# Own buffers for the third activation difference and the last x tile, and another order of VectorE's work, in the first down projection

### Which function is being tuned?

```python
# layer 0, per core: x is [4096, 1024]
xn = layernorm(x)
gate_x, gate_a = sigmoid(block_diag(xn, w_in)), sigmoid(block_diag(xn, w_a))
a = minimum(exp(-gate_a * (softplus(a_param) + 1e-3)), 1 - 1e-5)
normed = xn * gate_x * sqrt(maximum(1 - a * a, 1e-5))
p = maximum(shift(cumprod(a)), 1e-7)        # along the 4096 rows
s = p * cumsum((normed + 1e-7) / p)
h = gelu(xn @ ternary(W1).T + b1)           # [4096, 4096]
x = x + s * silu(h @ ternary(W2).T + b2)    # the down projection, "phase b"
# layer 1: layernorm twice, x @ W_in (z, xs, B, C, dt), scan, W_out,
# then a gated net with int8 weights, and x = x + s * g again
```

### What was edited?

- The third activation difference gets a buffer of its own, bS3, in pairs 1 to 14 instead of overwriting bq[2]. The next load of bq[2] then waits for VectorE to have made the difference, no longer for the product that reads it. In pair 0 that load waits for the 16th matmul of the fourth output. The queue issues the loads of bq[0] and bq[2] together, ahead of two x loads.
- The last x tile (m = 63) gets a buffer of its own, xr3, with its own count; it is loaded once the recurrence is done and the transposes of tile 56 are made, not when the store of m = 60 has landed. A VectorE result of stage c that shares those bytes waits for the store of m = 63.
- VectorE's order: in pair 0 the first difference for pair 1 moves ahead of the weight difference T3, of which GpSimd makes one half and VectorE the other, within pair 1. In pairs 2 to 13 the scans come right after the third difference, dve_b_1(4p) moves behind them, and dve_b_m comes before the two multiplications. For pairs 14 and 15 the order is written out one by one, with the layer norm of stage c split into three parts between them.
- GpSimd's order in pairs 0, 14 and 15 and the start of stage c's loads (when the last dve_b_m is done, two steps earlier in the queue) follow suit.

The diff, without the semaphores' allocation:

```diff
@@ -165,9 +165,11 @@
     sv = [at(f"sv{i}", o * K, [128, 8, 512], F32) for i, o in enumerate((79.75, 160))]
     gva = at("gva", 95.75 * K, [128, 8, 512], F32)
     gv = [gva[:, i, :] for i in range(8)]
+    xrb = xr + [at("xr3", 90.5 * K, [128, 512], F32)]
     rda = at("rda", 111.75 * K, [128, 8, 514], F32)
     bq = [at(f"bq{i}", (176 + 4 * i) * K, [128, 16, 128], BF16) for i in range(4)]
     bq3 = [bq[3], nc.alloc_sbuf_tensor_at("bq4", [128, 16, 128], BF16, offset=BTOK)]
+    bS3 = at("bS3", 30 * K, [128, 16, 128], BF16)
     T4, bS1, bS2 = at("T4", 34.25 * K, [128, 16, 512], F8), *(
         at(f"bS{i}", o * K, [128, 16, 128], BF16) for i, o in ((1, 42.25), (2, 46.25)))
     T1, T2 = (at(f"T{i}", o * K, [128, 16, 512], F8) for i, o in ((1, 50.25), (2, 58.25)))
...
@@ -820,28 +828,46 @@
             elif q == 1:
                 e.wait_ge(pe_dn, nd(p - 1, 2 if p == 1 else 6))
             elif q == 2:
-                e.wait_ge(pe_dn, nd(p - 1, 4 if p == 1 else 5))
+                if p == 1:
+                    e.wait_ge(pe_half, HALFB + 1)
+                else:
+                    e.wait_ge(dve_bh, 4 * (p - 2) + 3)
             elif p >= 2:
                 e.wait_ge(pe_dn, nd(p - 2, 4 if p == 2 else 7))
             to = bq3[p % 2] if q == 3 else bq[q]
             e.dma_start(out=to[:], in_=h1_d[n, :, 16 * hf:16 * hf + 16, :]).then_inc(d_h1[q], 16)
 
+    def xrm(m):
+
+        return xrb[3 if m == 63 else m % 3]
+
+    def x_there(m):
+
+        return (d_xr3, 80) if m == 63 else (d_xr[m % 3], 16 * (m // 3 + 1))
+
+    def x_gone(m):
+
+        return d_xo[m % 3], 16 * (m // 3 + 1)
+
     def sp_b_x(e, m):
         if m < 3:
             e.wait_ge(dve_w2, 96)
+        elif m == 63:
+            e.wait_ge(dve_r3, 64)
+            e.wait_ge(pe_svt, 56)
         else:
             e.wait_ge(d_xo[m % 3], 16 * (m // 3))
         n, hf = out_tile(m)
-        e.dma_start(out=xr[m % 3][:], in_=x[n * 128:(n + 1) * 128, hf * 512:(hf + 1) * 512]).then_inc(d_xr[m % 3], 16)
+        e.dma_start(out=xrm(m)[:], in_=x[n * 128:(n + 1) * 128, hf * 512:(hf + 1) * 512]).then_inc(x_there(m)[0], 16)
 
     def sp_b_c(e, Q):
 
-        if Q == 58:
-            e.wait_ge(dve_r3, 64)
+        if Q == 56:
+            e.wait_ge(dve_rm, 64)
             sp_c_load(e, 0)
             sp_c_load(e, 1)
-        if Q in (59, 60, 61, 62):
-            sp_c_load(e, Q - 57)
+        if Q in (57, 59, 61, 62):
+            sp_c_load(e, {57: 2, 59: 3, 61: 4, 62: 5}[Q])
 
     def sp_b(e):
         for m in range(3):
@@ -853,17 +879,20 @@
                 sp_b_x(e, 4 * p)
             sp_b_c(e, 4 * p)
             sp_b_rec(e, 4 * p + 1)
-            sp_b_h(e, p + 1, (0,))
+            sp_b_h(e, p + 1, (0, 2) if p else (0, 1, 2))
+            if p == 15:
+                sp_b_x(e, 63)
             if p:
                 sp_b_x(e, 4 * p + 1)
                 sp_b_x(e, 4 * p + 2)
             sp_b_c(e, 4 * p + 1)
             sp_b_rec(e, 4 * p + 2)
-            sp_b_h(e, p + 1, (2,))
             sp_b_c(e, 4 * p + 2)
             sp_b_rec(e, 4 * p + 3)
-            sp_b_h(e, p + 1, (1,))
-            sp_b_x(e, 4 * p + 3)
+            if p:
+                sp_b_h(e, p + 1, (1,))
+            if p < 15:
+                sp_b_x(e, 4 * p + 3)
             sp_b_c(e, 4 * p + 3)
         sp_c_xn(e, 3)
 
@@ -875,12 +904,12 @@
             e.tensor_sub(R[:, 0:512], R[:, 1:513], R[:, 0:512]).then_inc(pool_rd, 1)
 
     def pool_b_x(e, m):
-        e.wait_ge(d_xr[m % 3], 16 * (m // 3 + 1))
+        e.wait_ge(*x_there(m))
         e.wait_ge(dve_gs, m + 1)
-        e.tensor_add(xr[m % 3][:], xr[m % 3][:], gs[out_q(m)][:]).then_inc(pool_x, 1)
+        e.tensor_add(xrm(m)[:], xrm(m)[:], gs[out_q(m)][:]).then_inc(pool_x, 1)
         n, hf = out_tile(m)
         e.wait_ge(pool_x, m + 1)
-        e.dma_start(out=x1_d[n * 128:(n + 1) * 128, hf * 512:(hf + 1) * 512], in_=xr[m % 3][:]).then_inc(d_xo[m % 3], 16)
+        e.dma_start(out=x1_d[n * 128:(n + 1) * 128, hf * 512:(hf + 1) * 512], in_=xrm(m)[:]).then_inc(x_gone(m)[0], 16)
 
     def pool_b_wz(e, i):
 
@@ -891,36 +920,49 @@
         for i in parts:
             e.dma_start(out=wx[i][:], in_=Win[i * 128:(i + 1) * 128, 2048:4096]).then_inc(d_wx, 16)
 
-    def pool_b_c(e, Q):
-        if Q in (58, 59, 60, 61):
-            pool_c_r(e, Q - 58)
+    def pool_b_t3(e, i):
+
+        sl = slice(4 * i, 4 * i + 4)
+        e.wait_ge(pe_dn, 3)
+        e.tensor_sub(W2a[:, sl, 512:1024], W2a[:, 16:32, 512:1024][:, sl, :], W2a[:, sl, 512:1024], saturate=False).then_inc(pool_t3, 1)
 
     def pool_b(e):
         e.wait_ge(dve_w2, 96)
         e.wait_ge(pe_ffn, 256)
         for j in range(4):
             e.wait_ge(d_h[j], 16 * 32)
-        for p in range(16):
+        pool_b_rd(e, 0)
+        pool_b_rd(e, 3)
+        pool_b_x(e, 0)
+        pool_b_x(e, 1)
+        pool_b_t3(e, 2)
+        pool_b_t3(e, 3)
+        pool_b_x(e, 2)
+        for p in range(1, 15):
             pool_b_rd(e, 4 * p)
-            if p:
-                pool_b_x(e, 4 * p - 1)
-            pool_b_c(e, 4 * p)
-            if 1 <= p <= 8:
-                pool_b_wz(e, p - 1)
-            if p == 15:
-                e.wait_ge(pe_dn, nd(15, 2))
-                pool_b_wx(e, (4, 5, 2))
-            pool_b_c(e, 4 * p + 1)
-            if p == 15:
-                e.wait_ge(pe_dn, nd(15, 3))
-                pool_b_wx(e, (6, 7))
-                e.wait_ge(dve_bh, 4 * 14 + 4)
-                pool_b_wx(e, (3,))
-            pool_b_c(e, 4 * p + 2)
+            pool_b_x(e, 4 * p - 1)
+            if 2 <= p <= 8:
+                pool_b_wz(e, p - 2)
             pool_b_rd(e, 4 * p + 3)
             for i in range(3):
                 pool_b_x(e, 4 * p + i)
-            pool_b_c(e, 4 * p + 3)
+                if p == 14 and i == 0:
+                    pool_c_r(e, 0)
+        pool_c_r(e, 1)
+        pool_b_x(e, 59)
+        e.wait_ge(pe_dn, nd(14, 5))
+        pool_b_wz(e, 7)
+        e.wait_ge(pe_dn, nd(15, 2))
+        pool_b_wx(e, (4, 5, 2))
+        pool_c_r(e, 2)
+        e.wait_ge(pe_dn, nd(15, 3))
+        pool_b_wx(e, (6, 7))
+        e.wait_ge(dve_bh, 4 * 14 + 4)
+        pool_b_wx(e, (3,))
+        pool_b_x(e, 60)
+        pool_c_r(e, 3)
+        pool_b_x(e, 61)
+        pool_b_x(e, 62)
         e.wait_ge(pe_dn, nd(15, 7))
         pool_b_wx(e, (0, 1))
         pool_b_x(e, 63)
@@ -949,7 +991,9 @@
                 e.wait_ge(d_h1[2 * r], W1B + 16)
                 e.wait_ge(d_h1[2 * r + 1], W1B + 16)
             for f in range(32):
-                e.matmul(P[:], bq[2 * r + f // 16][:, f % 16, :], W2t[f][:, hf * 512:(hf + 1) * 512], start=(f == 0), stop=False)
+                t = e.matmul(P[:], bq[2 * r + f // 16][:, f % 16, :], W2t[f][:, hf * 512:(hf + 1) * 512], start=(f == 0), stop=False)
+                if i == 3 and f == 15:
+                    t.then_inc(pe_half, 1)
             if i == 0:
                 e.wait_ge(d_b2, 64)
             t = e.matmul(P[:], on3[:], b2s[:, 0:512], start=False, stop=(hf == 0))
@@ -999,10 +1043,11 @@
         pe_b_trans(e, 4 * p)
         if p == 15:
             pe_c_trans(e, 2)
-        e.wait_ge(dve_t, 16)
+        e.wait_ge(dve_t, 14)
+        e.wait_ge(pool_t3, T3B + 2)
         e.wait_ge(dve_bh, 4 * (p - 1) + 3)
         e.wait_ge(act_cp, c + 3)
-        product(X, bq[2], W2a[:, 0:16, 512:1024], None, False, True)
+        product(X, bS3 if p < 15 else bq[2], W2a[:, 0:16, 512:1024], None, False, True)
         pe_b_trans(e, 4 * p + 1)
         e.wait_ge(dve_bh, 4 * (p - 1) + 4)
         product(Z, bq[1], W2a[:, 16:32, 512:1024], None, False, True)
@@ -1068,7 +1113,10 @@
                 e.wait_ge(pe_dn, nd(p - 1, 3))
             e.tensor_sub(bS2[:], bS1[:], bq[0][:])._wait_ge(dve_bh, c + 1).then_inc(dve_bh, 1)
         if 3 in parts:
-            e.tensor_sub(bq[2][:], bq[0][:], bq[2][:])._wait_ge(dve_bh, c + 1).then_inc(dve_bh, 1)
+            if 2 <= p < 15:
+                e.wait_ge(pe_dn, nd(p - 1, 5))
+            S3 = bS3 if p < 15 else bq[2]
+            e.tensor_sub(S3[:], bq[0][:], bq[2][:])._wait_ge(dve_bh, c + 1).then_inc(dve_bh, 1)
         if 4 in parts:
             e.wait_ge(dve_bh, c + 2)
             e.tensor_sub(bq[1][:], bq[1][:], bS2[:])._wait_ge(pe_dn, nd(p, 4)).then_inc(dve_bh, 1)
@@ -1116,12 +1164,6 @@
         q, P, k = ((0, psum[1], 4), (3, psum[3 if p % 2 else 0], 5), (1, psum[2], 6))[i]
         e.wait_ge(act_cp, 3 * (p - 1) + i + 1)
         e.tensor_add(gs[q][:], gs[q][:], P[:])._wait_ge(pe_dn, nd(p, k)).then_inc(dve_bc, 1)
-
-    def dve_b_c(e, Q):
-        if Q in (60, 61, 62, 63):
-            dve_c_xt(e, Q - 60)
-        if Q in (58, 59, 60, 61):
-            dve_c_ln(e, Q - 58)
 
     def dve_b_first(e):
         dve_b_3(e, -1)
@@ -1136,37 +1178,79 @@
         dve_b_1(e, 3)
         dve_b_gs(e, 1)
         dve_b_m(e, 3)
-        for i in range(4):
-            dve_b_t3(e, i)
+        dve_b_hs(e, 1, (1,))
         dve_b_gs(e, 2)
-        dve_b_hs(e, 1, (1, 2))
```

(108 more changed lines are left out.)

### Where does the old version spend its time?

One profiled execution on the slowest core, in us unless ns is written; L12 is line 12 of the kernel. 1 busy time (PEld: TensorE's weight loads), 2 busy tenths in 40 slices (PEclk: granted clock), 3 DMA queues, 4 the chain that ended last, 5 costly groups with the idle time before them and its releaser, 6 DMA issues.

```text
span 2871.8 us, 40479 instructions; the slowest of 8 cores (2856.3 to 2871.8 us)
## 1 busy us (share of the span) xinstructions
PE 2713.8 (94%) x13654; PEld 1277.7 (44%) x13654; DVE 1755.1 (61%) x2783; ACT 1215.3 (42%) x1904; POOL 498.9 (17%) x477
## 2 busy tenths in 40 slices
PE   2589999999999988998999999999999999999998
PEld 1244444444444444444444444444444444444444
DVE  4844567588879863444443466666666637666666
ACT  4555555685657634334334333333433311221221
POOL 1001111135555542111110000000000012121111
PEclk9999999999999999999999999999999999999999
DMA  9378888557888767554433466644566564554543
GB/s 287 116 219 270 266 270 262 187 169 217 243 230 245 216 168 185 142 139 128 140 127 115 123 169 187 179 146 158 168 181 180 172 140 134 161 164 143 171 149 121
DMA packets 271033, 515.89 MB, mean 180 GB/s; under 512 B 24561, under 2 KB 149745, under 8 KB 267634
## 3 DMA queue, kind: packets, MB, share of 16 engines
q1 hardware_dynamic: 239442, 426.50, 47.2%
q0 software_dynamic: 31392, 86.80, 13.3%
HBM read 360.27 MB, written 185.20 MB: 190 GB/s over the span
## 4 chain that ended last, share of the span: by engine, by line
PE 74%; DMA 8%; DVE 7%; issue 4%; ACT 2%; SPq 2%; POOL 2%; DVEq 0%; POOLq 0%; ACTq 0%
PE ps L1711 12%; PE ps L1716 11%; PE ps L577 11%; PE ps L1958 9%; PE ps L1385 6%; PE ps L1994 6%; PE ps L1413 6%; PE ps L968 3%; DMA x<-xr 2%; DMA bq<-h 2%; SPq L461 2%; PE ps L1673 1%; POOL rda L875 1%; DMA xs<-xst 1%; PE ps L1677 1%
## 5 line engine op out<-in xcount | busy, mean ns | idle before, releaser
L577 PE MATMUL ps<-xnT,W1t 128*128 128x512 bf16 x2048 | 465.4, 383 | 16.5 <-DVE W1t L628 10.3
L577 PEld LDWEIGHTS ps<-xnT,W1t 128*128 128x128 fp8e4 x2048 | 201.7, 99 | 253.2 <-issue 30.1
L1799 DVE TENSOR_TENSOR hgs<-sg,ps 128x512 bf16<-128x512 bf16 x192 | 131.9, 688 | 293.0 <-PE ps L1716 187.8
L1857 ACT ACTIVATE sg<-ps 128x512 bf16<-128x512 f32 x192 | 111.7, 597 | 426.0 <-PE ps L1711 425.6
L769 ACT ACTIVATE hst<-ps,b1s 128x512 bf16<-128x512 f32 x256 | 173.0, 688 | 189.2 <-PE ps L577 189.1
L1385 PE MATMUL ps<-uT,wz 128*128 128x512 bf16 x1024 | 228.5, 382 | 0.0
L1413 PE MATMUL ps<-wx,uT 128*128 128x512 bf16 x1024 | 226.8, 381 | 0.0
L968 PE MATMUL ps<-W2a,bq 128*128 128x512 fp8e4 x960 | 217.0, 379 | 0.0
L1711 PE MATMUL ps<-xg,wga 128*128 128x512 bf16 x768 | 181.8, 379 | 3.7 <-ACT sg L1857 2.8
L1517 DVE TENSOR_TENSOR xst<-ps,bx 128x512 bf16<-128x512 f32 x128 | 86.8, 689 | 156.9 <-PE ps L1413 78.7
L1711 PE MATMUL ps<-xg,wgb 128*128 128x512 bf16 x768 | 181.7, 379 | 0.0
(11 more groups left out here) (265 smaller groups left out, 4396.1 us busy)
## 6 DMA issues: line engine op xcount, KB each, us to landing
h<-hst SPq DMA_DIRECT2D x128, 256.0 KB, 3.9
wst<-W2T POOLq DMA_DIRECT2D x64, 512.0 KB, 6.9
bq<-h SPq DMA_DIRECT2D x64, 512.0 KB, 8.2
gt<-thx SPq DMA_DIRECT2D x56, 512.0 KB, 4.1
hg<-hgs SPq DMA_DIRECT2D x48, 512.0 KB, 3.6
hq<-hg SPq DMA_DIRECT2D x64, 384.0 KB, 3.2
xt<-x SPq DMA_DIRECT2D x32, 512.0 KB, 7.3
wbp<-W1T SPq DMA_DIRECT2D x16, 1024.0 KB, 28.2
```

The lines of the kernel that those rows point to most:

```text
L577: i = e.matmul(psum[fbank(n)][:], W1t[dc][:, ft * 128:(ft + 1) * 128], xnT[b % 2][:, dc, :], start=(dc == 0), stop=(dc == 7))
L1799: e.tensor_mul(hgs[j][:, :, ft % 4, :], sg[i % 2].rearrange("p (c t) -> p c t", t=128), psum[2 + i % 2].rearrange("p (c t) -> p c t", t=12 ...
L1857: e.activation(sg[i % 2][:], psum[i % 2][:], AF.Silu, scale=1.0 / 127.0)._wait_ge(pe_g, i + 1).then_inc(act_g, 1)
```

### How long did it take before?

| what | value |
|---|---|
| time, median of 3 runs | 2870.37 us (2867.63 to 3237.57) |
| the profiled execution: time / span of its slowest core | 2873.37 us / 2871.8 us |
| spans of the 8 cores | 2856.3 to 2871.8 us |
| mean granted TensorE clock of the cores | 0.975 to 0.992 |
| TensorE busy (core 7) | 2713.8 us, 94% |
| VectorE / ScalarE / GpSimd busy | 61% / 42% / 17% |
| stage b on TensorE (core 7) | from 614.70 us to about 1096.5 us |
| TensorE busy in 1050 to 1100 and 1100 to 1150 us | 41.51 and 41.73 of 50 us, granted clock 0.90 and 0.93 |

### What was expected?

The prediction took TensorE to bound stage b and its end, with only idle gaps and slow groups behind them to win. Its terms, given as 35 us, less 10, made 25 us faster: 2845 us, range 2828 to 2862.

### Faster or slower?

Change in run time: -0.44%.

| | before | after |
|---|---|---|
| time, median of all runs | 2870.37 us (5 runs) | 2857.45 us (5 runs) |
| undisturbed runs | 2865.35 to 2872.24 us | 2854.69 to 2857.45 us; two further runs 2855.97 and 2857.80 us |
| ratio, after over before | | 0.9956 (95% interval 0.994 to 0.9972) |
| profiled execution: time / span of its slowest core | 2873.37 / 2871.8 us | 2854.69 / 2853.1 us |

A forecast was written before the change was run, and what follows sets the result against it.

The forecast's parts named there:

- the start: Start of stage b: moving T3 from ahead of pair 1's first difference on VectorE returns about 8 us.
- the end: End of stage b: TensorE waits 10.03 us during VectorE's layer norm, next product 2.3 us slow; 12 us to win.
- the middle pairs: Between: earlier bq[2] load removes 5.8 us of waits and some 5 us of slow products; scans save perhaps 3.
- the 10 us taken off: Deduction for T3's half on slower GpSimd, its x adds behind later dve_b_1, and split layer norms perhaps moving a gap.
- The gap of stage c: Stage c: 7.49 us gap hangs on the last x tile, which its own buffer brings forward; 7 us.
- The 3 us hoped from the scans: Between start and end: of 6.3 us TensorE waits for scans, VectorE's new order saves perhaps 3.
- strongest way to the other side: Later dve_b_1 delays GpSimd, store and x load; bq[1] late, 13 pairs lose 2.5 us each, leaving 2878 us; no chance given.

### Why was the prediction wrong in its size?

The time of 2857.45 us lies in the range of 2828 to 2862, and the change is faster, as forecast; but 25 us were forecast and 13 measured, half. The forecast's terms were 8 us at the start, 12 at the end, 7 in stage c and 13.8 in the middle pairs. That is 40.8 us and not the 35 us given as their sum; with it, less the 10 us taken off, the forecast would have been 30.8 us, still further off. Measured on TensorE as means of 8 cores the gain is 13.7 us: 8.1 in the head of stage c, 5.6 in the middle pairs, nothing at either end of stage b.

**Main cause of the outcome.** Two things gained. GpSimd issues the loads of wx (half of stage c's weights) earlier and apart from tile 60's store, so that the last x tile no longer holds up the layer norms of stage c: with GpSimd's old list, the shared x buffer and the late multiplication of tiles 60 and 61 the head of stage c took 40.13 us, with the new list and the other two left so 32.01 us. And the third difference has a buffer of its own: with bq[2] shared again, pairs 2 to 14 took 344.0 us, with the buffer 336.6 us on average over eight kernels. Against them stands VectorE's new order in pairs 2 to 13, which costs: with the old order and the buffer pairs 2 to 14 took 331.7 us, and the kernel ran at 0.9935 of the time before (0.9919 to 0.9952) instead of 0.9956 (0.994 to 0.9972).

**The start, 8 us forecast, 0.4 measured. This step failed first.** The prediction moved the first difference for pair 1 ahead of the weight difference T3 on VectorE and took T3's time off TensorE's wait; half of T3 went to GpSimd. VectorE did start it 6.9 us earlier, but GpSimd started its half of T3 0.02 us ahead of it and held it: 8.68 us instead of 1.21. With GpSimd's half made to wait until the differences were done, the difference took 1.23 us, but VectorE's scan and copy were held instead VectorE's own half of T3 ended no earlier (668.6 us in both runs), and TensorE waited 6.96 us for it three products later. So the start had a second limit right behind the first, which the prediction did not price. In both runs GpSimd's subtractions held VectorE while they ran, so VectorE's list became shorter by 5.1 us of work, but it lost some 7 us. The prediction took 10 us off for this and other things as a lump; it did not ask what GpSimd's work does to VectorE's.

By the Trainium skill, SBUF — State Buffer, section Who interferes with whom, a VectorE instruction with two inputs in SBUF and a GpSimd instruction that reads SBUF exclude each other for whole instructions, and the one that issues first goes first. By that rule the difference could not overlap T3, and this trace agrees: it ended 1.1 us after GpSimd's second T3 instruction. It was held through both of them, not only through the one that was running when it began.

**The end, 12 us forecast, none measured.** The gap of 10.03 us in pair 14 did close: pair 14 to 15 took 28.5 us instead of 39.5. But the layer norms of tiles 2 and 3 were put behind VectorE's additions of pair 15, which wait for TensorE's products, and TensorE's list wants their transposes in between: gaps of 2.56, 4.17 and 3.09 us and slow products behind them, 41.1 us for 30.0. The prediction named this danger but priced it inside the 10 us. With those parts moved ahead of the additions, the time from pair 14 to stage c fell by 9.6 us, but 5.9 us of that came back as a wait in stage c, for the stores at the end of x1 and then of zst: the next limit lies right behind.

**The gap of stage c, 7 us forecast, 8.1 measured: right in size, the cause only half.** The prediction gave it to the last x tile's own buffer. With that buffer taken away alone, next to nothing was lost (32.18 us instead of 32.01); with GpSimd's old order of loads and tiles 60 and 61 multiplied late the buffer by itself is worth 6.2 us. It would have done most of the work, but another part of the change, which the prediction did not name, had done it already. That the size came out is in part luck.

**The middle, 13.8 us forecast, 5.6 measured.** The waits for the first and second difference vanished, as forecast (4.7 us as a mean of the cores, none after). The 3 us hoped from the scans did not come (8.6 and 8.2 us), since VectorE's addition and fourth difference still stand ahead of the scans that TensorE waits for; and the new order added waits. The prediction's strongest way to the other side, that the later dve_b_1 delays GpSimd's x add, its store and the next x load, so that bq[1] is loaded late, was near what happened but not it. The load that TensorE came to wait for is that of bq[0], 1.4 us as a mean of the cores. It stands in the queue behind the x load that waits for the pair's second tile to be stored, and that tile is stored 1.6 us later because dve_b_m now stands ahead of its multiplication. The order costs 4.9 us in all, where 2.5 us in each of 13 pairs were feared. Another part of the cost is GpSimd's x add meeting the scans, as the traces show in one pair; neither way was isolated by a run of its own.

### What carries over to other kernels?

Before work is given to GpSimd, look at what VectorE does beside it: here the half of T3 that left VectorE was worth 5.1 us there and held other instructions of VectorE for some 7 us, one of them on the critical path. When a wait of one engine for another is taken away, look for the next thing in the same list that waits for the first engine itself; a gap that leaves one pair and reappears in the next shows in a table by stretch, not in a total. A change of many parts is best measured part by part: here one part had made another idle, and one part cost what two others gained.

### What did the runs show of the hardware?

- GpSimd's subtraction of 128x2048 fp8 elements took 3.8 to 4.3 us for each instruction (7.61 and 8.52 us for two). While it ran, VectorE's difference in bf16 took 8.68 us instead of 1.21, a scan 4.94 instead of 1.28, and a copy of two columns 3.72 instead of 0.15. The difference was held through both of GpSimd's instructions, not one.
- A store of 256 KB issued by GpSimd 7.5 and 4.3 us behind three loads of 512 KB from the same queue took 10.3 and 11.1 us until its buffer could be reused; 16 us behind them it took 3.8 us.
- Two loads of 512 KB that the queue issued 0.7 us apart (bq[0] and bq[2], core 3) took 18.9 and 20.2 us to land. As a mean of 8 cores the load of bq[2] took 6.1 us in the kernel before, where it was issued some 14 us behind that of bq[0], and 15.2 us in the changed kernel, where it was issued right behind it; it was issued 12 us earlier and landed 3 us earlier in its pair.
